# Rows of C by DMA in a selective-scan loop, and reordered gate computation in three expert stages

**Trace summary.** The page is one execution under the profiler, slowest core; times in us unless marked ns, Lnnn a source line. Parts: engine busy times, 40 slices in busy tenths (PEclk is TensorE's granted clock), DMA queues, the critical chain, the costliest instruction groups (busy, mean ns, idle before and its releaser), DMA issues. The chain is left out here.

```text
span 566.9 us, 6249 instructions
## 1 busy us (share of the span) xinstructions
PE 472.1 (83%) x2008; PEld 222.9 (39%) x2008; DVE 316.3 (56%) x446; ACT 277.4 (49%) x393; POOL 131.0 (23%) x100
## 2 busy tenths in 40 slices
PE   3989999998899898787999976577776877798895
PEld 2355544443464442334543533122222332354331
DVE  0052440245535435573337579899996999646254
ACT  1074577550362761613570695465552655175830
POOL 0000100000000048100200002566662666300077
PEclk9999889998999999995999999699997999998999
DMA  8920009300000192200000200000000000000391
GB/s 285 420 89 1 1 9 215 80 1 0 2 0 1 42 212 50 99 0 0 1 1 0 76 0 0 0 1 0 0 0 1 0 0 0 0 1 1 88 217 35
DMA packets 13153, 27.33 MB, mean 48 GB/s; under 512 B 1392, under 2 KB 11392, under 8 KB 12232
## 3 DMA queue, kind: packets, MB, share of 16 engines
q1 hardware_dynamic: 12732, 26.94, 16.7%
q10 hardware_dynamic: 396, 0.07, 0.1%
HBM read 26.28 MB, written 0.72 MB: 48 GB/s over the span
## 5 line engine op out<-in xcount | busy, mean ns | idle before, releaser
L1727 POOL TENSOR_TENSOR a3pr<-a3hst,a3cs 128x1024 f32<-128x1024 f32 x32 | 75.3, 2354 | 51.7 <-DVE a3hst L1805 36.4
L1556 PE MATMUL psum<-a3pr,small 128*128 128x512 f32 x128 | 63.3, 617 | 24.0 <-POOL a3pr L1727 24.0
L1805 DVE TENSOR_TENSOR_SCAN a3hst<-a3da,a3h,psum 128x1024 f32<-128x1024 f32 x32 | 75.1, 2347 | 4.2 <-DVE psum L1801 0.2
L1679 ACT ACTIVATE a3cs<-psum 128x1024 f32<-128x1024 f32 x32 | 32.7, 1023 | 46.2 <-POOL a3pr L1727 34.0
L860 POOL TENSOR_TENSOR h<-h,f1ge 128x342 f32<-128x342 f32 x24 | 20.4, 850 | 140.7 <-DVE f1ge L903 138.0
L215 ACT ACTIVATE sq<-psum 128x342 f32<-128x342 f32 x30 | 13.6, 455 | 74.2 <-PE psum L164 72.7
L820 ACT ACTIVATE f0hs<-psum,f0slab 128x684 f32<-128x684 f32 x48 | 37.8, 828 | 21.7 <-PE psum L737 21.6
L199 PE MATMUL psum<-small 128*128 128x342 f32 x134 | 43.2, 462 | 1.4 <-PEq L665 1.4
L1556 PEld LDWEIGHTS psum<-a3pr,small 128*128 128x128 f32 x128 | 21.9, 189 | 55.3 <-POOL a3pr L1727 39.6
L1801 DVE TENSOR_TENSOR psum<-a3u,psum 128x1024 f32<-128x1024 f32 x32 | 38.7, 1209 | 5.1 <-PE psum L1540 4.7
L737 PE MATMUL psum<-xl,f0slab 64*128 64x342 f32 x192 | 38.2, 517 | 2.5 <-ACT f0hs L820 1.2
(11 more groups left out here) (337 smaller groups left out, 772.9 us busy)
## 6 DMA issues: line engine op xcount, KB each, us to landing
f0gs<-f_gate_rows SPq DMA_DIRECT2D x10, 342.0 KB, 9.2
f1gs<-f_gate_rows SPq DMA_DIRECT2D x10, 342.0 KB, 9.7
f3gs<-f_gate_rows SPq DMA_DIRECT2D x10, 342.0 KB, 9.3
xt<-x_dram SPq DMA_DIRECT2D x2, 1152.0 KB, 8.3
f0slab<-f_slab_dram SPq DMA_DIRECT2D x1, 1804.0 KB, 18.8
xt<-x_dram SPq DMA_DIRECT2D x2, 896.0 KB, 12.4
f2slab<-f_slab_dram SPq DMA_DIRECT2D x1, 1350.0 KB, 5.6
f1slab<-f_slab_dram SPq DMA_DIRECT2D x1, 1032.0 KB, 24.1
```

The source lines that it names most:

```text
L1556: last = nc.tensor.matmul(y_bank[:, half], chip.w("ident"), pr[:, k, 512 * half:512 * half + 512], start=False, stop=False, skip_group_che ...
L1679: nc.scalar.activation(cs[:, k], c_at, ACT.Copy).then_inc(s["c_sb"], 1)
L1727: nc.gpsimd.tensor_tensor(pr[:, k], hst[:, k], cs[:, k], ALU.mult).then_inc(s["prod"], 1)
L1805: nc.vector.tensor_tensor_scan(hst[:, k], da[:, k], b_at[k], h0[:, b, bass.ds(2 * i + k, 1)], ALU.mult, ALU.add).then_inc(s["scan"], 1)
```

**Starting point.**

| what | value |
|---|---|
| time, median of 3 runs | 570.93 us (570.61 to 571.52) |
| profiled execution | 568.65 us, its span 566.9 us |
| mean granted clock | 0.956 |
| busy: TensorE, VectorE, ScalarE, GpSimd | 83%, 56%, 49%, 23% |
| layer 0 experts | about 65.6 to 146 us |
| layer 1 experts | about 187 to 230 us |
| state loop | about 361 to 491 us |
| layer 3 experts | about 519.6 to 563.5 us |
| one step: B times u, scan (VectorE) | 1.21 us, 2.35 us |
| one step: product (GpSimd) | 2.35 us |
| one step: spread of B, spread of C, adding up (TensorE) | 0.60, 0.60, 1.98 us |
| one step: dA, copy of C (ScalarE) | 1.15 us, 1.02 us |

**Computes.**

```python
# layer 3 mixer: 16 states for each of 128 channels
dA = jnp.exp(dt[..., None] * A)
dBx = dt[..., None] * Bm[:, :, None, :] * xc[..., None]
def step(h, inp):
    dA_t, dBx_t, c_t = inp
    h = dA_t * h + dBx_t
    y = jnp.einsum('bds,bs->bd', h, c_t)
    return (h, y)
y = ys.swapaxes(0, 1) + Dp * xc
y = y * jax.nn.silu(z)
return y @ W_out.T
...
# layer 0 experts ("switch"): top 1 of 8, with a capacity
pos = (jnp.cumsum(one_hot, axis=0) * one_hot).sum(-1) - 1
kept = pos < C
y_tok = ybuf[idx, pos_g] * (prb * kept)[:, None]
...
# layer 1 ("mask") and layer 3 ("logits") experts: top 2 of 8
out = jnp.einsum('ted,te->td', y, gates)
```

**Patch.** In the mixer, the rows of C go to DRAM and each comes back by a DMA broadcast to 128 partitions, into a ring of four; TensorE's spread of C and ScalarE's copy are gone. The product of the last step is made in two halves, one on GpSimd and one on VectorE, and what follows it is done in halves. In the experts fewer units are computed ahead, the routing's parts are placed earlier in the streams of TensorE and ScalarE, the "switch" kind sends its gates from `cnt` without a copy and makes its six constant products later, and the other kinds rotate the second layer over four PSUM banks.

```diff
+        self.c_rows = nc.dram_tensor("c_rows", (NB, 16, TP), F32, kind="Internal").ap()
...
-EARLY = {"switch": 22, "mask": 14, "logits": 16}
-GATES_AFTER = {"switch": 8, "mask": 6, "logits": 10}
-ROUTED_AFTER = {"switch": 4, "mask": 8, "logits": 6}
-FIRST_COUNTED = 12
+EARLY = {"switch": 16, "mask": 10, "logits": 12}
+GATES_AFTER = {"switch": 5, "mask": 6, "logits": 8}
+ROUTED_AFTER = {"switch": 2, "mask": 8, "logits": 5}
+FIRST_COUNTED, BIAS_AT = 12, 6
...
-        const_bank = [chip.psum[:, n] for n in (0, 1, 2, 0, 1, 2)]
+        out_bank = [chip.psum[:, n] for n in ((0, 1) if switch else (0, 1, 2, 7))]
+        n_out = len(out_bank)
+        const_bank = [chip.psum[:, n] for n in (2, 7, 2, 7, 2, 7)]
...
                 pe.wait_ge(s["rows_f"], 1)
-                for n in range(NCH):
-                    constant(n)
                 pe.wait_ge(s["total"], 1)
                 nc.tensor.matmul(pc[0:e2, 1, 0:1], chip.w("shift", rows=e2), cnt[:, NTOK - 1:NTOK],
                                  start=True, stop=True).then_inc(s["total"], 1)
                 for n in range(FIRST_COUNTED, early):
                     first(n)
-                pe.wait_ge(s["rows_sb"], 1)
-                for n in range(NCH, 2 * NCH):
+                pe.wait_ge(s["thr"], 1)
+                for n in range(NCH):
                     constant(n)
-                pe.wait_ge(s["const_sb"], 2 * NCH)
...
+                if switch and n == BIAS_AT:
+                    pe.wait_ge(s["rows_sb"], 1)
+                    for m in range(NCH, 2 * NCH):
+                        constant(m)
...
-                steps.settle(v, nc.vector.scalar_tensor_tensor(cnt[:, :], cnt[:, :], thr[:, :], r["rows"][0:e2, :],
-                                                               ALU.is_le, ALU.mult))
-                nc.vector.tensor_copy(r["rows"][0:e2, :], cnt[:, :]).then_inc(s["rows_sb"], 1)
+                nc.vector.scalar_tensor_tensor(cnt[:, :], cnt[:, :], thr[:, :], r["rows"][0:e2, :],
+                                               ALU.is_le, ALU.mult).then_inc(s["rows_sb"], 1)
...
+            def keep(b):
+                sp.wait_ge(s["dbl_sb"], NCH * (b + 1))
+                sp.dma_start(chip.c_rows[b], dbl[16:32, b]).then_inc(s_kept[b], 16)
+
+            def load(n):
+                b, state = divmod(n, n_s)
+                sp.wait_ge(s_kept[b], 16)
+                if n >= C_RING:
+                    sp.wait_ge(s["prod"], n - C_RING + 1 + 2)
+                sp.dma_start(cs[:, n % C_RING], chip.c_rows[b, state, 1:NTOK].unsqueeze(0).to_broadcast([128, MAIN])
+                             ).then_inc(s_c[n % C_RING], 16)
...
                     for k in range(2):
                         spread_b(b, i + 1, k)
-                        spread_c(b, i + 1, k)
                         add_up(b, i, k)
...
+            for half in range(2):
+                if half == 0:
+                    pe.wait_ge(s["prod"], n_s * NB + 2)
+                else:
+                    pe.wait_ge(s["last_prod"], 1)
+                nc.tensor.matmul(y_bank[:, half], chip.w("ident"), pr[:, 1, 512 * half:512 * half + 512], start=False,
+                                 stop=False, skip_group_check=True).then_inc(s["last_summed"], 1)
...
-                        act.wait_ge(s["prod"], 2 * i + g + 1)
-                        act.wait_ge(s["c_spread"], 2 * i + g + 1)
-                        nc.scalar.activation(cs[:, k], c_at, ACT.Copy).then_inc(s["c_sb"], 1)
...
+            def product(b, i, k, n=MAIN):
+                g = n_s * b + k
+                pool.wait_ge(s["scan"], C_RING * i + g + 1 + 2)
+                pool.wait_ge(s_c[k], 16 * i + 16 * (n_s * b // C_RING + 1))
+                pool.wait_ge(s["summed"], C_RING * i + g + 1)
+                nc.gpsimd.tensor_tensor(pr[:, k % 2, 0:n], hst[:, k % 2, 0:n], cs[:, k, 0:n], ALU.mult).then_inc(s["prod"], 1)
...
+            nc.vector.tensor_tensor(pr[:, 1, 512:MAIN], hst[:, 1, 512:MAIN], cs[:, C_RING - 1, 512:MAIN], ALU.mult
+                                    ).then_inc(s["last_prod"], 1)
             first_output(1)
-            gated(1)
+            for half in range(2):
+                v.wait_ge(s["last_summed"], half + 1)
+                nc.vector.tensor_tensor(main(u[:, 1], half), y_bank[:, half], main(z[:, 1], half), ALU.mult
+                                        ).then_inc(s["last_yo"], 1)
```

More of the change, by code:

```diff
@@ L673, in experts2 @@
         s = {x: chip.stage_sem(name + "_" + x) for x in
-             ("d", "exp", "gap", "weights", "gates", "rows", "rows_f", "rows_sb", "total", "first", "act", "second", "zero",
+             ("d", "exp", "gap", "weights", "gates", "rows", "rows_f", "rows_sb", "total", "first", "act", "second", "zero", "thr",
               "scaled", "added", "const", "const_sb", "written", "done", "step")}
@@ L707, in _ @@
         def _(sp):
-            kept = chip.gate_rows[name]
+            kept, gates = chip.gate_rows[name], cnt if switch else r["rows"]
             for c in range(NCH):
                 sp.wait_ge(s["rows_sb"], 1 if switch else c + 1)
-                sp.dma_start(kept[:, c * CH:(c + 1) * CH], r["rows"][0:e2, c * CH:(c + 1) * CH]).then_inc(s_kept[c], 16)
+                sp.dma_start(kept[:, c * CH:(c + 1) * CH], gates[0:e2, c * CH:(c + 1) * CH]).then_inc(s_kept[c], 16)
             for n, (c, first_e, end_e) in enumerate(GATE_GROUPS):
@@ L741, in second @@
                 q, c, e, h = unit(n)
-                if h == 0 and q >= 2:
-                    pe.wait_ge(s["scaled"], q - 1)
+                if h == 0 and q >= n_out:
+                    pe.wait_ge(s["scaled"], q - n_out + 1)
                 pe.wait_ge(s["act"], n + 1)
                 for b in range(NB):
-                    last = nc.tensor.matmul(pa[64 * b:64 * b + 64, q % 2, 0:CH], second_w(e, h),
+                    last = nc.tensor.matmul(out_bank[q % n_out][64 * b:64 * b + 64, 0:CH], second_w(e, h),
                                             hs[:, n % ring, b, :], start=(h == 0), stop=(h == hc - 1),
@@ L753, in constant @@
                 c = n % NCH
+                if n >= 2:
+                    pe.wait_ge(s["const_sb"], n - 1)
                 if n >= NCH:
-                    pe.wait_ge(s["const_sb"], n - NCH + 1)
-                    rows, weights = chunk(r["rows"][0:e2], c), chip.w(name + "_b2", rows=e2)
+                    rows, weights = chunk(cnt[0:e2], c), chip.w(name + "_b2", rows=e2)
                 else:
@@ L832, in _ @@
                     route_weights(chip, r, s)
-                if switch and n == FIRST_COUNTED:
-                    for m in range(NCH):
-                        const_sb(m)
                 hidden_act(n)
             if switch:
-                for m in range(NCH, 2 * NCH):
+                for m in range(NCH):
                     const_sb(m)
@@ L843, in _ @@
                         hidden_act(m + early)
+                if switch and n == BIAS_AT:
+                    for m in range(NCH, 2 * NCH):
+                        const_sb(m)
                 if kind == "mask" and n + 2 + early == n_units:
@@ L878, in _ @@
                 v.wait_ge(s["total"], 2)
-                steps.settle(v, nc.vector.tensor_scalar(thr[:, :], pc[0:e2, 1, 0:1], -1.0, float(CAPACITY), ALU.mult, ALU.add))
-                steps.settle(v, nc.vector.scalar_tensor_tensor(cnt[:, :], cnt[:, :], thr[:, :], r["rows"][0:e2, :],
-                                                               ALU.is_le, ALU.mult))
-                nc.vector.tensor_copy(r["rows"][0:e2, :], cnt[:, :]).then_inc(s["rows_sb"], 1)
+                nc.vector.tensor_scalar(thr[:, :], pc[0:e2, 1, 0:1], -1.0, float(CAPACITY), ALU.mult, ALU.add).then_inc(s["thr"], 1)
+                v.wait_ge(s["thr"], 1)
+                nc.vector.scalar_tensor_tensor(cnt[:, :], cnt[:, :], thr[:, :], r["rows"][0:e2, :],
+                                               ALU.is_le, ALU.mult).then_inc(s["rows_sb"], 1)
             else:
@@ L898, in gated @@
                     nc.vector.copy_predicated(chunk(picked, c), gs[:, c, e].bitcast(mybir.dt.uint32),
-                                              pa[:, q % 2, 0:CH]).then_inc(s["scaled"], 1)
+                                              out_bank[q % n_out][:, 0:CH]).then_inc(s["scaled"], 1)
                     return
@@ L902, in gated @@
                     v.wait_ge(s["added"], q - 1)
-                nc.vector.scalar_tensor_tensor(ge[:, q % 2], pa[:, q % 2, 0:CH], col(e, hc), gs[:, c, e],
+                nc.vector.scalar_tensor_tensor(ge[:, q % 2], out_bank[q % n_out][:, 0:CH], col(e, hc), gs[:, c, e],
                                                ALU.add, ALU.mult).then_inc(s["scaled"], 1)
@@ L912, in finish @@
                 v.wait_ge(s["scaled"], n_e * (c + 1))
+                v.wait_ge(s["const_sb"], NCH + c + 1)
                 steps.settle(v, nc.vector.tensor_tensor(y, y, chunk(bias, c), ALU.add))
@@ L1447, in _ @@
             norm_vector(chip, k_next, chip.xl, banks=centred_in)
```

(53 more changed lines are left out.)

**Forecast.** It took VectorE to bound the state loop's 3.60 us steps and TensorE to bound layer 0's experts. Gains of 1.9 + 2.2 + 2.2 + 2.0 = 8.3 us, taken as 7.5, gave 563.4 us, range 558.5 to 568.5.

**After the run.** New time over old: 0.9892, so faster.

The changed kernel took 564.63 us, the median of 4 runs (562.19 to 565.17), beside 570.77 us (569.35 to 571.52, 4 runs) for the kernel before on the same chip: a ratio of 0.9892 with a 95% interval of 0.9868 to 0.9916, or 6.2 us less (4.8 to 7.5). The profiled execution took 565.17 us, its span 563.2 us. That is 3.7 us under the span of before (566.9 us); this pair shows less than the medians do, since the profiled execution of before was a short one (568.65 us) and that of after a long one. A few executions of these kernels ran longer at a lower granted clock (the new mixer alone was profiled in one, 579.41 us at 0.924); the medians count them, the ratios and their intervals do not.

A forecast was written before the change was run, and what follows sets the result against it.

The forecast's parts named there:

- layer 0's term: Layer 0's experts, bound by TensorE: six fewer early units, constants moved off the gates' way and less idling give about 2 us.
- the 0.8 us held back for waits for gates: Allowance for waits for gates: of the summed 8.3 us only 7.5 us were taken as the gain.
- Nothing inside the state loop: Mixer's state loop: VectorE fills each 3.60 us step, so removing TensorE's spread of C and ScalarE's copy gains nothing.
- No wait for the loads of C: Mixer's state loop: DMAs bring 512 KB a step at 146 GB/s, beside 220 GB/s shown, so no wait.
- 1.9 us at the loop's end: Mixer, after the last scan: halving the serial product, adding up and gating, with parts overlapping, gives back about 1.9 us.
- 2.2 us in each of the experts of layers 1 and 3: Experts of layers 1 and 3: four fewer early units leave fewer additions queued on GpSimd, saving 2.2 us each.
- The clock as the way to the other side: State loop: TensorE at 1.2 GHz, steps of 5.16 us, eleven costing 17 us, about 580 us; chance of slower 0.09.

**Why the prediction came out as it did.**

The measured 564.63 us lies 1.2 us above the 563.4 that were forecast, but the terms of the sum didn't all hold. That the total came so near is in part luck: layer 0's term was 1.7 us too large and that of the loop's end 0.6, layer 1's was 0.8 too small, and the 0.8 us held back for waits for gates covered half of the 1.6 us that were then missing, though no such wait cost anything.

**The main cause of the gain is the shorter queue of additions on GpSimd in the top-2 experts of layers 1 and 3.** These stages end with additions of 0.98 us each, one behind the other. With 4 fewer units computed ahead, the second layers start sooner, and four more additions are done while first and second layers still alternate. The last unbroken run fell from 16 to 12 additions in layer 1 (15.75 to 11.80 us) and from 18 to 14 in layer 3 (17.73 to 13.79 us). In layer 1, where of the numbers only the count of early units changed, the balance comes out at a full clock: the first addition comes 3.60 us sooner, two more pairs of units at 2.65 us each run in alternation (5.30 us), four queued additions fewer save 3.94 us, together 2.24 us, and the last addition ends 2.26 us sooner. The expert stages changed alone gave 6.0 us of the 6.2 (564.30 us against 570.38, ratio 0.9895, 0.9864 to 0.9926). The seven numbers of the three tables (units computed ahead, and the places of the routing's parts) changed alone gave 3.7 us (0.9935, 0.9909 to 0.9961), and the rest of the expert code alone 0.3 us (0.9995, 0.9975 to 1.0016), which can't be told from nothing. That the three figures don't add up exactly lies within their intervals; whether numbers and code help each other is left open.

- *Nothing inside the state loop, as VectorE fills a step of 3.60 us.* It held. A step is still 3.60 us, although TensorE's spread of C and ScalarE's copy are gone (in the loop TensorE is busy for 11 us less and ScalarE for 32). With nothing changed but the rows of C, by DMA into a ring of four, the kernel took 569.73 us against 570.38 (0.9995, 0.9977 to 1.0014).
- *No wait for the loads of C.* It held: 3.6 us from issue to landing in a ring of four steps, and in all 32 products GpSimd waited last for VectorE's scan.
- *1.9 us at the loop's end, where the last product is split between GpSimd and VectorE.* The mechanism held, the size didn't: 1.30 us by the trace (10.63 to 9.33 us from the last scan's start to the last copy of the projection). Half of the whole product's 2.34 us is 1.17, but the half on GpSimd took 1.77, which is the 0.60 us that are missing. VectorE's half ran during the first 0.65 us of it, and VectorE's next, small multiplication, which takes 0.15 us in the kernel before, took 1.23 and ended 0.03 us behind GpSimd's half. All of these read two tensors from SBUF, so the two engines seem to hold each other up there; no run has the half product without VectorE's half beside it. The Trainium skill says in "GPSIMD Engine Reference", section "Specifications", that GpSimd shares its SBUF interfaces with VectorE, with contention where a VectorE instruction has two SBUF inputs. The trace agrees, the excess of 0.60 us being close to the overlap of 0.65. The runs' times don't resolve this term: with the new mixer and the old experts the ratio was 0.9984 (0.9949 to 1.0019), and the changed kernel with its loop's end made whole again took 563.20 us and wasn't slower.
- *2.2 us in each of the experts of layers 1 and 3.* It held for layer 3 (48.64 to 46.53 us with only the expert stages changed; in the changed kernel's own trace 47.66, with more time at 1.2 GHz). Layer 1 gave 3.0 us (48.79 to 45.81, both at full clock): 2.3 from the numbers, as forecast, and 0.7 from the four PSUM banks behind the last addition, which weren't in the sum.
- *About 2 us in layer 0's experts, from six fewer early units, constants off the way to the gates and less idling.* This is the step that failed: it was 0.3 us. The stage took 86.78 us where only the rows of C were changed and 86.51 where only the expert stages were. Each had 6.9 us at 1.2 GHz, half of it at the start and half where TensorE sets the pace. The second layers do start 7.1 us sooner, 19.8 us after the first matmul instead of 26.9. But TensorE bounds the stage, and what was taken from the front is done behind: three pairs of first layers at 1.35 us (4.05), three constants (2.3), and three more pairs of second layers done in alternation at 1.30 us instead of 1.18 in an unbroken run (0.4). That leaves 0.4 us of 7.1. The forecast had counted the gains at the front as if the work behind them stayed the same.
- *0.8 us of the sum held back for waits for gates.* They cost nothing. The changed kernel's layer 1 has one such wait, by which a pair of gate multiplications on VectorE began at 206.61 instead of 206.18 us; the next pair began at 208.83, in its place again:

```profile
203.53 1.15 DVE L908 SCALAR_TENSOR_TENSOR f1ge<-psum,f1slab,f1gs 128x342 f32<-128x342 f32 x2 [1.50 <-PE psum L749]
206.61 1.06 DVE L908 SCALAR_TENSOR_TENSOR f1ge<-psum,f1slab,f1gs 128x342 f32<-128x342 f32 x2 [1.93 <-DMA f1gs<-f_gate_rows]
208.83 1.15 DVE L908 SCALAR_TENSOR_TENSOR f1ge<-psum,f1slab,f1gs 128x342 f32<-128x342 f32 x2 [1.17 <-PE psum L749]
```

- *The clock as the way to the other side: with less work TensorE may be granted 1.2 GHz, and steps of 5.16 us would cost 17 us.* TensorE does get 1.2 GHz for longer in the mixer, some 28 us with only the rows of C changed against 16 to 20 us in the kernels with the old mixer, but the stage is only 0.3 us longer. Those spells lie at the loop's start and where the sequence changes; in one of them TensorE's work of a step took 4.84 us and a single step grew, to 3.84 us. The steps between the spells keep 2.4 GHz with 2.58 us of TensorE's work in 3.60. Elsewhere the granted clock did eat part of the gain. Spells of about 3.5 us at 1.2 GHz cost up to 1.7 us where TensorE sets the pace. One of them falls at the start of layer 1's row attention (35.4 us instead of 33.75) in three of the four traces with the new numbers and in none of the four with the old ones. Whether the new schedule brings it about, or where the spells fall by chance, wasn't tried.

The sum corrected by the traces is 3.0 + 2.1 + 0.3 + 1.3 = 6.7 us, less the lost clock; the times show 6.2.

**What to carry to other kernels.**

Where a stage ends in a queue on another engine, count how many of its items are left when the producer stops doing anything else; computing less ahead shortens that queue, even if the producer's own total stays the same. Where the producer itself bounds the stage, the same edit only moves work from the front to the back and gives next to nothing. Offloading engines that run in another's shadow (here 11 us of TensorE and 32 us of ScalarE) doesn't change the time, and splitting one operation between VectorE and GpSimd, each reading two tensors from SBUF, shortened it by 0.58 us where half would have been 1.17.

**What the runs showed of the hardware.**

TensorE was granted 1.2 GHz for some 3.5 us of a stretch in which it had no gap. This is its timeline in layer 0 of the kernel with only the expert stages changed:

```profile
91.59 2.36 PE L762 MATMUL psum<-cnt,small 16*128 16x342 f32 x6
93.88 1.66 PE L748 MATMUL psum<-f0hs,f0slab 128*64 128x342 f32 x8
95.47 2.65 PE L739 MATMUL psum<-xl,f0slab 64*128 64x342 f32 x8
98.05 1.44 PE L748 MATMUL psum<-f0hs,f0slab 128*64 128x342 f32 x8
99.42 1.42 PE L739 MATMUL psum<-xl,f0slab 64*128 64x342 f32 x8
```

Eight matmuls of the first layers take 2.65 us and 4 us later 1.42, and the stretch that holds them shows a mean granted clock of 0.79:

```profile
92.00:100.00 8.00, 7.90 (x34) 3.35 (x34) 1.00 (x2) 3.62 (x6) 0.00 (x0) 0.79 1.10 221
```

TensorE was busy for 7.90 of these 8.00 us. In the changed kernel the spell fell at the same place of the stage; in the kernel before, one fell in its last run of second layers (8.72 us, where the run before it took 7.12). Single executions of the changed kernel lay between 562.19 and 565.17 us. A gain of one microsecond in 565 was seen only in the trace, between two marks that no spell touched.

GpSimd and VectorE held each other up where instructions of both read two tensors from SBUF. Beside GpSimd's whole product of 2.34 us, a VectorE instruction of one element per partition took 2.13 us and ended with it (485.59 to 487.72 us in the kernel before, the product 485.36 to 487.70). It took 2.13 us in all six traces with the whole product, and 0.22 us in the two with halves, where GpSimd was idle by then. Inside the loop, where VectorE's scan and multiplication each read one stream from PSUM, GpSimd's product beside them took 2.35 us, the same as at the loop's end without them (2.34).
